# One-hot rows of edges built in bf16 with the chunk innermost, and row parts summed by VectorE, in a four-stage graph network

### Which function is being tuned?

```python
def rgcn_conv(x, src, dst, edge_type, W, root, bias):   # called twice, 8 relations
    x_src = x[src]
    msg = 0
    for r in range(8):
        msg = msg + where((edge_type == r)[:, None], x_src @ W[r], 0)
    cnt = zeros((num_nodes, 8)).at[dst, edge_type].add(1.0)
    norm = 1.0 / maximum(cnt[dst, edge_type], 1.0)
    return segment_sum(msg * norm[:, None], dst) + x @ root + bias
...
xi, xj = x[edge_src], x[edge_dst]                       # reaction
msg = edge_vals[:, None] * xi * xj / (5.0 + 0.9 * xi + 0.1 * xj)
f = 0.1 + x * (1 - x / 5) * (x - 1) + segment_sum(msg, edge_src)
```

### Which lines change?

In the relational layer VectorE waits for the gather itself and sums the three parts straight from PSUM with one reduction a half; ScalarE's copy to rows3 and GpSimd's two additions are gone. The one-hot by destination is now made by VectorE in bf16, laid out with the 20 chunks innermost ([128 lanes, 20 chunks]), from two bf16 operands whose innermost step is one: lanes_b, a table made once, and a row of recs_b. ScalarE widens it to f32 and back to the chunk-major order, for TensorE. In the reaction layer the same function makes ohe_b, and TensorE reads its weights from it with a step of 20 elements. Bank 7 is free for the next gather once the reduction (before: the copy) is done.

```diff
-        rows3 = lay([2, UCH, 3 * CH])
...
-        recs_b = lay([NCH], BF16)
-        ohe_b = lay_rea([2, UCH, P], BF16)
+        recs_b = lay([2, NCH], BF16)
+        ohe_b = lay([2, P, UCH], BF16)
+        lanes_b = lay([P, UCH], BF16)
+        assert lay_rea.at <= rel_at + 2 * 2 * UCH * P
...
-            def add_parts(to, three, n):
-                g.tensor_tensor(to, three[:, :, 0:CH], three[:, :, CH:2 * CH], ALU.add).then_inc(S("rows_half"), 1)
-                pool.wait_ge(S("rows_half"), n + 1)
-                g.tensor_tensor(to, to, three[:, :, 2 * CH:3 * CH], ALU.add).then_inc(S("rows_summed"), 1)
-
-            for m in range(4 * UNITS):
-                n, cols = m // 2, slice(m % 2 * SPLIT, (m % 2 + 1) * SPLIT)
-                pool.wait_ge(S("rows3_copied"), m + 1)
-                if n >= 2:
-                    pool.wait_ge(S("spread_made"), m - 3)
-                add_parts(got[:, n % 2, 0, cols, :], rows3[:, n % 2, cols, :], m)
...
                             pe.wait_ge(S("ohsT_made"), n + 1)
                             if n or half:
-                                pe.wait_ge(S("rows3_copied"), 2 * n + half)
+                                pe.wait_ge(S("rows_summed"), 2 * n + half)
                             gather(n, half, 7, ohsT, cols).then_inc(S("gathered"), 1)
                         if u:
                             pe.wait_ge(S("spread_made"), 2 * (n - 1) + half + 1)
-                            pe.wait_ge(S("ohe_made"), n)
+                            pe.wait_ge(S("ohe_widened"), n)
...
-                        mm = pe.matmul(sums3[:, bass.ds(to[c], 3 * CH)], ohe_b[:, n % 2, c, :], msg[:, (u - 1) % 2, c, :],
+                        mm = pe.matmul(sums3[:, bass.ds(to[c], 3 * CH)], ohe_b[:, n % 2, :, c], msg[:, (u - 1) % 2, c, :],
...
                 for n in range(l * UNITS, (l + 1) * UNITS):
-                    for half in range(2):
-                        if n >= 2:
-                            act.wait_ge(S("rows_summed"), 2 * (n - 2) + half + 1)
-                        act.wait_ge(S("gathered"), 2 * n + half + 1)
-                        a.copy(rows3[:, n % 2, half * SPLIT:(half + 1) * SPLIT, :],
-                               ps[:, 7, 0:SPLIT * 3 * CH].rearrange("p (c k) -> p c k", c=SPLIT)).then_inc(S("rows3_copied"), 1)
+                    if n >= 2:
+                        act.wait_ge(S("unit_summed"), n - 1)
+                    act.wait_ge(S("ohe_made"), n + 1)
+                    a.copy(ohe[:, n % 2, :, :], ohe_b[:, n % 2, :, :].rearrange("p e c -> p c e")).then_inc(S("ohe_widened"), 1)
...
-            def edge_rows(n, u, to, lanes, index):
-                if n >= 2:
-                    dve.wait_ge(S("unit_summed"), n - 1)
-                v.tensor_tensor(to[:, n % 2, :, :], bc(lanes.unsqueeze(1), [P, UCH, P]), bc(index, [P, UCH, P]), ALU.is_equal) \
-                 .then_inc(S("ohe_made"), 1)
+            def edge_rows(n, u, index):
+                v.tensor_tensor(ohe_b[:, n % 2, :, :], lanes_b, bc(index[:, u * UCH:(u + 1) * UCH].unsqueeze(1), [P, P, UCH]),
+                                ALU.is_equal).then_inc(S("ohe_made"), 1)
 
             dve.wait_ge(S("recs_in"), 16)
+            v.tensor_copy(lanes_b, bc(iota_f[:, :].unsqueeze(2), [P, P, UCH]))
+            v.tensor_copy(recs_b, recs.rearrange("p j k -> p k j")[:, 0:2, :])
...
-                    edge_rows(n, u, ohe, iota_f[:, :], recs[:, u * UCH:(u + 1) * UCH, 1:2])
+                    if n >= 2:
+                        dve.wait_ge(S("ohe_widened"), n - 1)
+                        dve.wait_ge(S("unit_summed"), n - 1)
+                    edge_rows(n, u, recs_b[:, 1, :])
                     for half in range(2):
                         cols = slice(half * SPLIT, (half + 1) * SPLIT)
-                        dve.wait_ge(S("rows_summed"), 2 * n + half + 1)
+                        dve.wait_ge(S("gathered"), 2 * n + half + 1)
+                        done(v.tensor_reduce(got[:, n % 2, 0, cols, :],
+                                             ps[:, 7, 0:SPLIT * 3 * CH].rearrange("p (c q k) -> p c k q", c=SPLIT, q=3), AX.X, ALU.add),
+                             "rows_summed", 2 * n + half + 1)
...
-            step(v.tensor_copy(recs_b, recs[:, :, 0]))
...
-                    dve.wait_ge(S("rows3_copied"), 4 * UNITS + 2 * u + k + 1)
+                    dve.wait_ge(S("rows3_copied"), 2 * u + k + 1)
...
-                edge_rows(n, u, ohe_b, iota_b[:, :], recs_b[:, u * UCH:(u + 1) * UCH].unsqueeze(2))
+                dve.wait_ge(S("unit_summed"), n - 1)
+                edge_rows(n, u, recs_b[:, 0, :])
```

### What does the profiler show before the change?

How to read it: one execution, slowest core, us unless ns; L and a number is a source line. 1 busy time by engine, 2 the same in 40 slices (tenths; PEclk the granted TensorE clock), 3 DMA queues, 4 the chain that set the end, 5 groups by cost and what they waited for, 6 DMA issues and landing times.

```text
span 6410.8 us, 79948 instructions
## 1 busy us (share of the span) xinstructions
PE 4126.3 (64%) x24589; PEld 2740.4 (43%) x24589; DVE 5285.2 (82%) x7719; ACT 1867.0 (29%) x3874; POOL 2996.1 (47%) x2522
## 2 busy tenths in 40 slices
PE   3633333336687888888888655488888888555554
PEld 1422222223344333333333222178777787444443
DVE  8577777774325999999999899899977998699999
ACT  1167777771101333333333222111111111111111
POOL 3777777700004555555555465367756776000000
PEclk6555555558886888888888777789988998555555
DMA  1111111110001111111111111122212222233331
GB/s 38 37 39 28 29 28 28 28 63 2 0 3 26 46 46 46 46 47 48 47 47 46 33 27 26 51 83 87 83 58 74 84 85 81 83 107 116 107 115 68
DMA packets 192200, 342.44 MB, mean 53 GB/s; under 512 B 71443, under 2 KB 116134, under 8 KB 191295
## 3 DMA queue, kind: packets, MB, share of 16 engines
q1 hardware_dynamic: 130095, 315.83, 14.6%
q0 software_dynamic: 61712, 21.50, 2.5%
HBM read 267.74 MB, written 75.91 MB: 54 GB/s over the span
## 4 chain that ended last, share of the span: by engine, by line
DVE 39%; PE 25%; POOL 15%; issue 15%; ACT 3%; DMA 1%; DVEq 0%; SPq 0%; POOLq 0%; ACTq 0%
POOL sorted_d L634 12%; PE ps L1042 7%; DVE arena L1712 5%; PE ps L845 5%; PE ps L905 4%; DVE arena L1855 3%; PE ps L991 3%; DVE arena L1850 2%; DVE arena L1924 2%; DVE arena L1918 2%; DVE arena L1734 2%; DVE arena L1723 2%; POOL arena L689 2%; DVE arena L1584 2%; PE ps L1015 2%
## 5 line engine op out<-in xcount | busy, mean ns | idle before, releaser
L644 POOL DMA_INDIRECT arena<-h_tab,arena x808 | 885.5, 1096 | 1371.1 <-DMA h_tab<-nodes 686.6
L634 POOL DMA_INDIRECT sorted_d<-arena x808 | 859.5, 1064 | 302.2 <-issue 256.8
L905 PE MATMUL ps<-arena,ident 128*128 128x512 f32 x1616 | 913.4, 715 | 107.9 <-DVE arena L1741 107.9
L1042 PE MATMUL ps<-arena 128*128 128x128 f32 x6000 | 815.5, 295 | 46.2 <-DVE arena L1879 41.0
L1042 PEld LDWEIGHTS ps<-arena 128*128 128x128 f32 x6000 | 759.1, 206 | 61.3 <-issue 56.0
L1015 PE MATMUL ps<-arena 128*128 x6000 | 549.3, 205 | 292.4 <-issue 277.9
L1584 DVE TENSOR_TENSOR arena<-arena,ps 128x128 f32 x1500 | 429.1, 286 | 246.4 <-PE ps L816 81.1
L1015 PEld LDWEIGHTS ps<-arena 128*128 128x128 bf16 x6000 | 431.8, 105 | 424.7 <-issue 334.0
L687 POOL TENSOR_TENSOR arena<-arena 128x160 f32<-128x160 f32 x300 | 428.4, 1428 | 394.7 <-ACT arena L1293 393.9
L1712 DVE TENSOR_TENSOR arena<-ps,arena 128x1024 f32<-128x1024 f32 (+1 forms) x504 | 574.3, 1187 | 31.9 <-PE ps L886 16.8
L1879 DVE TENSOR_TENSOR arena<-arena 128x1280 f32<-128x1280 bf16 x300 | 511.9, 1706 | 83.1 <-POOL arena L689 83.1
(11 more groups left out here) (379 smaller groups left out, 7088.4 us busy)
## 6 DMA issues: line engine op xcount, KB each, us to landing
arena<-rows_d SPq DMA_DIRECT2D x300, 640.0 KB, 3.9
comb_d<-arena SPq DMA_DIRECT2D x101, 384.0 KB, 2.8
feat_d<-nodes SPq DMA_DIRECT2D x101, 200.0 KB
arena<-feat_d SPq DMA_DIRECT2D x101, 200.0 KB
arena<-h_tab,arena POOLq DMA_INDIRECT x983, 2.7
sorted_d<-arena POOLq DMA_INDIRECT x808
arena<-fresh_d SPq DMA_DIRECT2D x101, 64.0 KB, 2.8
ef_d<-in_edge_attr_dram SPq DMA_DIRECT2D x1, 6445.0 KB
```

The costliest lines, as they stand in the source:

```text
L634: g.indirect_dma_start(sorted_d, bass.IndirectOffsetOnAxis(idx[:, c:c + 1], axis=0), rec[:, s, t, :], None).then_inc(S(f"scattered{t % 2}" ...
L644: g.indirect_dma_start(hsrc[:, t % 3, s, :], None, h_tab[0], bass.IndirectOffsetOnAxis(from_i[:, c:c + 1], axis=0)).then_inc(S(f"hsrc_in{t ...
L905: mm = pe.matmul(ps[:, 4, :], ident[:, :], terms[:, t % 2, slot, :], start=slot == 0, stop=slot == SLOTS - 1)
L1042: mm = pe.matmul(acc[:, bass.ds(to[c // GRP], P)], ohe[:, (n - 1) % 2, c, :], spread[:, (n - 1) % 2, c, :], start=False, stop=False, skip_ ...
```

### How fast was the old version?

| what | value |
|---|---|
| median of 3 runs | 6409.02 us |
| the profiled execution's own time | 6412.65 us |
| its span in the trace | 6410.8 us |
| busy share: PE, DVE, ACT, POOL | 64%, 82%, 29%, 47% |
| mean granted TensorE clock | 0.712 |
| relational stretch 5200 to 5480 us: DVE and PE busy, granted clock | 216.36 and 241.94 of 280 us, 0.87 |
| relational stretch 4320 to 4600 us: DVE and PE busy, granted clock | 262.44 and 245.80 of 280 us, 0.94 |
| reaction stretch 6000 to 6400 us: DVE and PE busy, granted clock | 387.13 and 212.07 of 400 us, 0.50 |
| VectorE's reduction of up to 480 PSUM columns to 160 at L1941, x3 | 566 ns mean |
| copy by ScalarE of 1024 f32 columns at L1217 | 1084 ns mean |

### What did the forecast say?

VectorE, with TensorE close behind, was taken to bound the relational layer, and VectorE alone the reaction layer. 6409 - 50 (relational) - 104 (reaction) + 4 (new tables) = 6259 us; predicted 6262 us, 6190 to 6370.

### Did it help?

Change in run time: -2.4%.

The changed kernel took 6255.45 us (median of 4 runs, 6253.9 to 6255.87) against 6411.9 us (4 runs beside it): a ratio of 0.9756, 95% interval 0.9739 to 0.9773. It is faster by 156 us; 6262 us were predicted.

What follows compares the result with a forecast made beforehand.

Steps and rivals of the forecast that it cites:

- The reaction layer: Reaction layer: VectorE alone bounds it; its one-hot falls from 2.83 to 1.45 us, 75 times, saving 104 us.
- The relational layer: Relational layer: the unit falls from 7.9 to about 7.55 us, 0.35 x 150 = 50 us saved.
- VectorE's unit: Relational layer after the change: 0.95 + 1.45 + 1.2 + 3.0 and 0.3 of waits, 6.9 us.
- TensorE's pace: Relational layer: TensorE sets the unit at 7.3 us, about 7.55 with stretches at the lower clock.
- VectorE's terms: Relational unit: one-hot 1.45 us, two reductions 0.6 us each, spreads without GpSimd some 1.5 each, waits 0.3.
- The 7.31 us between two gathers before: Relational layer before: one half's gather follows the same half's of the preceding unit by 7.31 us where it does not wait.
- ScalarE's widening: Relational layer: widening the one-hot takes 2.7 us by the 1084 ns of the table; even twice that fits in the unit.
- The strongest way to a slower kernel: Reaction layer: TensorE's weight loads at 40-byte steps take four times 0.13 us; unit 17.3 us, kernel some 6760; slower 0.12.
- The milder form of this fear: Reaction layer: if TensorE's weight load only doubles, the layer saves nothing and the kernel takes 6355 us.

### Why was the prediction right, and which of its sizes were off?

The main cause of the 156 us is one instruction of VectorE, the one-hot by edge, which fell from 3.03 us (relational, in f32) and 2.83 us (reaction, in bf16 already) to 1.49 us once all of its operands were bf16 with an innermost step of one. About 95 of the 156 us come in the reaction layer: with the relational layer put back as it was, the kernel took 6316.8 us against 6412.3. The other 61 us come in the relational layer.

**The reaction layer.** The prediction said that VectorE bounds it and that 75 one-hots would each save 2.83 - 1.45 us, 104 us. VectorE was busy 387 of 400 us before and is busy 387 of 400 after, the one-hot took 1.49 us, and the layer became 100 us shorter: 75 x (2.83 - 1.49). The type of its operands did not change here: it was the index, broadcast along the innermost axis before and further out after, that made the difference between 2825 and 1488 ns for 2560 columns. The Trainium skill, "VectorE: DVE Perf Modes", Mode 2×_1P (pack two bf16 into one 32-bit read), says that the mode with two results a cycle asks for a 16-bit type and a step of one; the traces agree with that.

**The relational layer.** The prediction put VectorE's unit (20 chunks of edges) at 6.9 us after the change, TensorE's pace at 7.3, or 7.55 with the stretches at the lower clock, and the saving at 50 us; both convolutions together became 63 us shorter. VectorE's terms were about right: spreads of 1.49 us without GpSimd beside them (1.5 taken), and two reductions of 657 ns. For the reductions 0.6 us was taken from a mean of 566 ns that mixes two sizes; the reductions of 480 columns in that group took 651 ns already. VectorE then waits 0.85 us a unit for the gather, where 0.3 was allowed.

The step that was mis-sized is TensorE's pace: units take 7.42 us on average and not 7.55, and took 7.87 before. The 7.31 us between two gathers before was taken for its fastest, but about one unit in four has no idle time ahead of its first gather and then lasts some 6.7 us at TensorE where nothing else holds it up, in the trace before (6.68 us from 4210.83 to 4217.51) as in the trace after (6.72). And the slow stretches became rarer with the waits: TensorE had waited 41 us for VectorE's spreads, which is gone, and its accumulating products, the same work, are busy for 786 us instead of 816, at a mean granted clock of 0.93 instead of 0.91 (4200 to 5300 us). That the waits brought the lower clock is not shown by a run of its own; in the two kernels with units of 8.4 us, described below, the same products were busy for 840 and 848 us.

That TensorE sets most of this layer now is shown from both sides: with two of 20 accumulating products left out of each unit the kernel took 6206.2 us, 49 us less for 70 us of TensorE's work, while 73 us of work added to VectorE cost 27 us, to 6282.6. VectorE is so close behind that neither bound is clean: its own work makes up 6.7 us of a unit.

**What the prediction did not see.** It treated the parts of the relational change as a sum, and they are not one. With the sums moved to VectorE but the one-hot left in f32 the kernel took 6398.3 us, 82 us above the kernel with the reaction layer alone (6316.8); with the one-hot in bf16 but the copies and additions left with ScalarE and GpSimd it took 6389.4 us, 73 us above. Together they take 61 us off. The short one-hot gives VectorE 1.5 us a unit, of which the two reductions then use 1.3, and the reductions take the copies out of ScalarE's queue, in which they otherwise stand behind a widening and hold up the single gather bank. The second half of that was tested: with the widening of a half cut from 2503 to 1262 ns by another order of reading (which puts the one-hot's columns in the wrong order), the kernel in which ScalarE copies and GpSimd adds took 6246.5 us instead of 6389.4, and TensorE's wait for the copies fell from 157 to 2 us.

**ScalarE's widening** (of the bf16 one-hot to f32). Predicted at 2.7 us, from a mean of 1084 ns that mixes 1024 and 768 columns (1024 alone took 1105), it takes 4.84 us, and the prediction's allowance of twice 2.7 covered it. It lies off the path there: in the trace after, ScalarE is idle for 419 us ahead of it. Reading at a step of 40 bytes doubles its price (2503 against 1262 ns for 1280 columns). The Trainium skill, "SBUF — State Buffer", Door 1 (the DMA port swizzle), says that accesses which each cross into another line of 16 bytes pay a penalty; on ScalarE the traces agree, with twice the time. No run here tells the crossing of a line from any step above one.

**The strongest way to a slower kernel** was that TensorE loads its weights at the same step of 40 bytes. It did not come: 20 products took 2.68 us against 2.62, at a granted clock of 0.50 in both traces, and the gather for the next unit kept its distance (5.37 us behind the products, 5.34 before). A single load is recorded as longer, 146 ns against 104, but the group of 20 is not. By the Trainium skill, "SBUF — State Buffer", Door 1, a price was to be feared here too. On this engine, with 128 columns a load at the lower of its two clock levels (1.2 GHz), the trace shows next to none. Whether that also holds at 2.4 GHz no run here shows. The milder form of this fear, a load of twice the length, was summed wrongly: 20 more times 0.13 us on a unit of 9.8 give 12.4 us, above the 11.9 of the kernel before, so it would have meant a longer reaction layer and some 6400 us, not 6355.

### What carries over to other kernels?

When one operand of a two-source VectorE instruction is a broadcast along the innermost axis, turn the layout so that the broadcast lies further out, and check which engine then has to read across the grain: on ScalarE that doubled the price, on TensorE's weights at 1.2 GHz it was all but free. When work moves between engines, look at the queue it leaves and the queue it enters, in order of issue, and not at busy shares alone: here each half of the relational change, made alone, lengthened that layer (by 82 and 73 us), and only both together shortened it. When two engines stand within half a microsecond of each other, price a change at the second one as well, and expect a part of the gain or loss and not all of it.

### What did the runs show of the hardware that was not expected?

ScalarE widens 1280 bf16 columns to f32 in 1262 ns in order and in 2503 ns at a step of 40 bytes; TensorE's 20 weight loads and products at the same step took 2.68 us instead of 2.62.

VectorE's spread took 1706 ns on average while GpSimd added beside it as before, and 1493 ns without. The mean hides two cases, and both stand in the trace of the kernel before (GpSimd's two additions are L687 and L689, the spread is L1879):

```profile
4613.03 0.54 POOL L687 TENSOR_TENSOR arena<-arena 128x160 f32<-128x160 f32 x1
4613.10 1.82 DVE L1879 TENSOR_TENSOR arena<-arena 128x1280 f32<-128x1280 bf16 x1 [0.42 <-POOL arena L689]
4613.65 1.66 POOL L689 TENSOR_TENSOR arena<-arena 128x160 f32<-128x160 f32 x1
...
4615.34 1.49 DVE L1879 TENSOR_TENSOR arena<-arena 128x1280 f32<-128x1280 bf16 x1 [0.42 <-POOL arena L689]
...
4615.96 1.27 POOL L687 TENSOR_TENSOR arena<-arena 128x160 f32<-128x160 f32 x1 [0.66 <-ACT arena L1293]
```

The spread is lengthened by 0.34 us where one addition is under way as it starts and the next begins inside it (191 spreads, 1.83 us on average); where only one addition begins inside it, it keeps its 1.49 us (78 spreads), and the addition alone is drawn out, as from 0.5 to 1.27 us here. The one-hots of the same kernel divide in the same way, 3.16 against 2.81 us. So overlap by itself is not what VectorE pays for. With the one-hot alone changed, no spread overlaps an addition (1493 ns), and it is the bf16 one-hot that holds the pair of them: 1.83 us, in the mean of both layers 1711 ns instead of 1488.
